# Token loads of the fifth expert pair issued ahead of the wait for the scattered bases (windowed attention with a top-1 mixture of experts)

### What does this kernel compute?

```python
x = x + attention(layernorm(x))          # 16 heads of 8, a window of 32 keys
x = x + ffn(layernorm(x))

# ffn: every token goes through its best expert (index 7 means none) and through a shared one
logits = x @ w_router
probs = softmax(logits)
topk_vals, topk_idx = top_k(probs, 2)
up, gate = x @ w_up[e], silu(x @ w_gate[e])           # 7 experts, 128 -> 512
exp_out = (up * gate) @ w_down[e]                     # 512 -> 128
out = 2.0 * topk_vals[..., 0:1] * exp_out[topk_idx[..., 0]]
return out + (x @ ws_up * silu(x @ ws_gate)) @ ws_down
```

### Which lines change?

The four token loads of pair 4 (the fifth pair) are issued before SyncE's wait on `base_scattered` instead of after the first four base loads. `load_pair(4)` has a wait of its own: `xT_ready` of 3, which is that the third pair has been turned and its slot of `xs` is free. Nothing else is changed.

```diff
             sp.wait_ge(x_scattered, 16 * NT)
             for n in range(4):
                 load_pair(n)
+            load_pair(4)
             sp.wait_ge(base_scattered, 16 * LATE * TPB)
             for i in range(RING):
                 load_base(i, i, wait=False)
-            load_pair(4)
             for i in range(RING, MT):
                 if i % 2 == 0 and i // 2 + 3 < NPAIR:
                     load_pair(i // 2 + 3)
```

### What does the profiler show before the change?

How to read it: one execution, slowest core, us unless ns; L and a number is a source line. 1 busy time by engine, 2 the same in 40 slices (tenths; PEclk the granted TensorE clock), 3 DMA queues, 4 the chain that set the end, 5 groups by cost and what they waited for, 6 DMA issues and landing times. The chain is left out here.

```text
span 308.8 us, 11890 instructions
## 1 busy us (share of the span) xinstructions
PE 293.2 (95%) x4834; PEld 242.9 (79%) x4834; DVE 224.7 (73%) x442; ACT 148.2 (48%) x230; POOL 174.4 (56%) x269
## 2 busy tenths in 40 slices
PE   8999999999799998889999999999989999999994
PEld 8846576657476666567888888889989999999993
DVE  5699999889779898876798655476677867865442
ACT  3544444545435476567273233244454554555530
POOL 6799476933214872391017777636467656655344
PEclk9999999999979999999999999999999999999998
DMA  7971414132313232109951233234244444334321
GB/s 195 338 194 55 109 44 119 47 108 53 97 42 109 50 98 62 56 15 392 345 158 55 91 114 111 88 73 86 62 85 95 87 88 96 73 80 82 72 51 27
DMA packets 52503, 32.46 MB, mean 105 GB/s; under 512 B 25424, under 2 KB 46676, under 8 KB 52450
## 3 DMA queue, kind: packets, MB, share of 16 engines
q1 hardware_dynamic: 47968, 23.18, 30.2%
q0 software_dynamic: 2880, 6.43, 6.0%
q10 hardware_dynamic: 1602, 2.10, 2.2%
HBM read 13.72 MB, written 11.95 MB: 83 GB/s over the span
## 5 line engine op out<-in xcount | busy, mean ns | idle before, releaser
L693 POOL DMA_INDIRECT out<-y,xn_base x38 | 38.6, 1015 | 38.9 <-DVE y L1390 37.7
L790 ACT ACTIVATE Pr<-psS 128x1024 f32<-128x1024 f32 x32 | 32.8, 1026 | 30.3 <-PE psS L1499 30.3
L1375 DVE TENSOR_TENSOR Pr<-psS,PT 128x512 f32<-128x512 f32 x38 | 26.1, 686 | 23.9 <-PE psS L1762 12.2
L907 ACT ACTIVATE PT<-psS 128x512 f32<-128x512 f32 x38 | 22.7, 597 | 38.9 <-PE psS L1762 30.2
L978 DVE TENSOR_REDUCE row_max<-psS 128x16 fp32r<-128x1024 f32 x32 | 37.7, 1218 | 4.8 <-PE psS L1487 4.7
L1760 PE MATMUL psS<-xT_hi,taken_parts 128*128 128x256 f32 x128 | 38.3, 299 | 0.0
L874 ACT ACTIVATE PT<-psS 128x512 f32<-128x512 f32 x32 | 19.1, 597 | 38.9 <-PE psS L1633 28.8
L1040 DVE STREAM_TRANSPOSE PT<-Pr 128x1024 f32<-128x1024 f32 x32 | 37.4, 1206 | 0.1
L1762 PE MATMUL psS<-xT_hi,taken_parts 128*128 128x256 f32 x128 | 36.1, 282 | 0.0
L536 POOL TENSOR_TENSOR rows<-rows,proj 128x256 f32<-128x256 f32 x15 | 10.9, 726 | 44.7 <-ACT proj L796 44.1
L1761 PE MATMUL psS<-xT_lo,taken_parts 128*128 128x256 f32 x128 | 35.9, 281 | 0.0
(11 more groups left out here) (227 smaller groups left out, 669.8 us busy)
## 6 DMA issues: line engine op xcount, KB each, us to landing
sorted_rows<-pad_rows SPq DMA_DIRECT2D x9, 528.0 KB, 6.1
xn_base<-sorted_rows SPq DMA_DIRECT2D x38, 66.0 KB, 1.9
rows<-in_L_attn_x SPq DMA_DIRECT2D x8, 256.0 KB, 6.0
xs<-sorted_rows SPq DMA_DIRECT2D x64, 32.0 KB
VD_even<-V SPq DMA_DIRECT2D x28, 72.0 KB, 2.8
VD_odd<-V SPq DMA_DIRECT2D x28, 72.0 KB, 2.5
w_sb<-in_L_ffn_w_gate ACTq DMA_DIRECT2D x1, 1792.0 KB, 12.8
Kx<-K SPq DMA_DIRECT2D x28, 64.0 KB, 2.2
```

What stands on the lines that cost most here:

```text
L693: pool.indirect_dma_start(out=out_list, out_offset=bass.IndirectOffsetOnAxis(tok_u[:, r, :], 0), in_=y[:, r, :], in_offset=None, bounds_ch ...
L790: nc.scalar.activation(Pr[:, half, :], psS[:, half, :], ACT.Exp, scale=SCALE).then_inc(exp_done, 1)
L1375: nc.vector.tensor_tensor(hs[:, k % PLACES, :], psS[:, k % 2, 0:512], sg[:, k % 2, :], ALU.mult).then_inc(eh_done, 1)
```

### How long did it take before?

| | |
|---|---|
| time, median of 3 runs | 310.01 us (309.22 to 312.88) |
| the profiled execution's own time | 310.81 us |
| its span | 308.8 us |
| TensorE busy | 293.2 us (95%) |
| VectorE busy | 224.7 us (73%) |
| ScalarE busy | 148.2 us (48%) |
| GpSimd busy | 174.4 us (56%) |
| granted TensorE clock, mean | 0.991 |

### Faster or slower?

The kernel needs nearly the same time, 0.46% less.

The changed kernel takes 308.01 us (median of 19 runs, 306.92 to 309.41) against 309.43 us (19 runs, 308.67 to 312.88). The ratio is 0.9954, with a 95% interval of 0.9936 to 0.9973: 1.42 us faster, by the interval 0.8 to 2.0 us. Executions over 1.5% above the fastest of the same kernel are left out of all ratios.

What follows compares the result with a forecast made beforehand. The prediction took TensorE to bound the kernel from 225 us to the end. Removing its single 1.2 us wait gave 310.0 - 1.2 = 308.8 us, range 307.7 to 310.3, with 0.97 for within 2%.

Steps and rivals of the forecast that it cites:

- TensorE bounds this stage: From 225 us to the end TensorE bounds the kernel; its waits hold a single entry, 1.2 us, for VectorE's gate-times-up product.
- a wait saved there travels to the end: TensorE waits for nothing behind its 1.2 us entry, so the gain reaches the kernel's end: 310.0 to 308.8 us.
- the late tokens of the fifth pair are the cause: VectorE stands 1.30 us for these tokens before turning them at 226.35 us, which makes its product for TensorE late.
- SyncE's idle time ahead of its wait: SyncE stood from 213.18 to 219.86 us; pair 4's loads would go out there, between about 213.2 and 215.6 us.
- the bases don't suffer: Base loads still begin at 219.86 us, as SyncE is idle again by then; VectorE's 1.64 us base wait stays.
- strongest rival: Pair 4's packets hold up the last base scatters by 2.3 us, less 1.2 saved: 311.1 us; no separate chance given.
- VectorE's second base wait of 0.37 us: VectorE's base waits of 1.64 and 0.37 us were both to stay, the transpose starting at 225.05 us.
- The term of 1.2 us: TensorE's one wait, for VectorE's product, shrinks to nearly nothing as that product follows 1.30 us earlier; saves 1.2 us.

### Why was the prediction right?

The main cause of the measured outcome is that TensorE's only wait in the last third of the kernel, 1.23 us in the trace of before, is gone. The kernel went from 309.43 to 308.01 us, and the same two traces, counted from the point of the change on, differ by 1.51 us: 1.23 us of idle time and 0.28 us of a restart that spaces the products by more than the steady 2.31 us.

- *That TensorE bounds this stage, and that a wait saved there travels to the end.* Right. Once the wait is gone, the products follow at 2.31 us each, and the distance between the traces at that point (3.01 us, of which 1.62 us arose ahead of the change) is still there at the last products (3.13 us).
- *That the late tokens of the fifth pair are the cause.* Right, and shown from both sides. With the four loads put two microseconds later still, the stall was 3.83 us, where the executions of the kernel before have 1.2 to 1.9 us, and the time was 1.0133 times (1.0057 to 1.0209) that of before. With the loads early and a copy of them in the old place, so that the queue behind the bases was as before, the stall was gone and the time was 0.9895 times (0.9858 to 0.9932) that of before.
- *That SyncE's idle time ahead of its wait is where they must go.* Right. With the loads ahead of the bases but still behind the wait, the ratio to the kernel before was 1.0025 (0.9977 to 1.0073): the stall only moved from the tokens to the bases, where it took 3.00 us.
- *That the bases don't suffer.* The prediction's strongest rival had the early packets hold up the scatters of the bases. The prediction was right. From the end of the last base scatter to the first base load it took 1.38 us before and 1.37 us after, and VectorE's wait for that base stayed, 1.64 and 1.68 us.
- *That VectorE's second base wait of 0.37 us stays.* Wrong, and without weight for the time: neither trace of the changed kernel has it, nor have two further executions of the kernel before. It belonged to that one execution.
- *The term of 1.2 us.* The size forecast held for the medians (1.42 us, interval 0.8 to 2.0), but it was read from one execution, and taken as idle time alone. The forecast time, 308.8 us, came out 0.8 us above the measured 308.01 us; 0.6 us of that is its starting point, 310.0 us from three runs, where nineteen runs gave 309.43 us. That this one execution came so near to the medians is in part luck: in three executions of the kernel before, the stall was 1.23, 1.34 and 1.92 us. From the product in front of it over the next four, compared with the 9.23 us that these take in the changed kernel (222.19 to 231.42 us), they cost 1.51, 1.62 and 3.74 us. Beyond its idle time, the third cost 1.82 us and the other two 0.28 us each. The 1.54 us between them fit the granted clock: behind the longer stall alone it fell to 0.50, about a microsecond after TensorE had resumed, and it was back at 1.00 by 232 us, which adds up to 1.71 us of missing clock. How often an execution of the kernel before falls into which case was not measured.
- *The gain of 2.3 us (1.3 to 3.3) when the change was timed again.* The two intervals overlap, so the two gains needn't differ. If they do, the clock behind the stall is not the whole reason: 11 of the 29 executions of the kernel before on that occasion had a mean granted clock of 0.997 or more, which leaves about 1 us of missing clock at most, no room for the drop above. Their median was 310.87 us, against 308.10 us for the six such executions of the changed kernel. What else there is in it stays open, since these executions left no trace.

The clock at 0.50 is the lower of two levels, 1.2 GHz, and 1.00 is 2.4 GHz. The Trainium skill, in "TensorE: Matmul & The Clock Gate" (Part 1), has a table with these two states and gives the lower one as that of an idle array. The traces agree on the two levels: TensorE had idled ahead of the lower one, and 7 matmuls went into a microsecond there, against 11 at the upper one.

### What carries over to other kernels?

On a queue that issues in order, ask of every item behind a wait whether it needs that wait: here four loads whose own condition held 6.7 us earlier stood behind a wait that concerned others, and they belong ahead of it, not merely ahead of the work that needed it. Read such a gain from the engine that bounds the stage: VectorE stood 1.64 us for bases too, and that cost nothing, since TensorE shows no wait behind it. And look at several executions before a stall of one microsecond is taken for its price, since a longer one can cost clock as well: a stall of 1.92 us cost 3.74 us here.

### What did the hardware show beside this?

The clock: in five traces with such a stall, TensorE's clock stayed at 1.00 after 1.23 and 1.34 us of idle time and fell to 0.50 after 1.92, 3.00 and 3.83 us. The first two are the kernel before, and so is the third; the fourth has the loads behind the wait but ahead of the bases, and the fifth has them later still. The last three cost, over the idle time, 1.82 us each (3.74 - 1.92, and, by the three products behind the stall, 4.82 - 3.00 and 5.65 - 3.83), the first two 0.28 us each.

A base load right behind the fifth pair's four token loads was used 3.47 us after its issue, against 1.94 us when the last load ahead of it had gone out 4.9 us earlier. The Trainium skill says, in "DMA: Bandwidth & Descriptors" (Queues, rings and completion order), that each DMA engine takes the descriptors of one ring in their order; the 1.5 us more fit this, as the four loads of small packets went out on the same queue just ahead of the base. That they are the cause was not shown, since no run separates them from other traffic.
